# Cross-attention and a top-2 expert layer on one core: weight parts split elsewhere, gate logits in two steps, scatters with another waiting rule

### What is the reference?

```
x = x + attention(layernorm(x), ctx)       # softmax over 128 columns; skip product added
h = layernorm(x)
logits = h @ W_gate + b_gate               # 8 experts
top_idx = top_k(logits, 2)
y = relu(h @ W_e[e] + b_e[e])              # for the two chosen experts
out = x + mean(y over the two)
```

### What was edited?

The attention no longer splits weights. The gate logits are made in two products: four with the centred gate weights as the stationary side, into four groups of 32 partitions (`parts`), and one with `pick`, which adds the four groups. `place_vs` moves from VectorE to ScalarE, the second norm of the last three tiles from GpSimd to ScalarE, and the product `hi_token` from VectorE to ScalarE. Slots are found by a rounding addition in float32 in place of an integer shift. Each expert gets at least two slot tiles (`LEAST`), so there are up to 28 tiles in place of 23. A scatter waits for the third last, for the second last where its code is 1, and for the last where it is 2. Empty slots point out of bounds and are dropped, where they had been added to spare rows.

```diff
-    SLOT_TILES = MIN_TILES + E - 1
+    LEAST = 2
+    SLOT_TILES = 2 * (C * B // P) + LEAST * (E - 2)
+    GW = P // NCH
+    NRT = 3
-        HI_START, HI_WAIT, HI_ROUTE, HI_EACH = 2, 2, 20, 2
-        HI_TILES = range(1, NT - 1)
-        LO_BODIES = range(2, NT - 1)
-        LO_EARLY, LO_EACH = 10, 3
+        ACT_NORM2 = range(NT - 3, NT)
+        HI_START, HI_ROUTE, HI_GATHER, HI_EACH = 2, 12, 9, 2
+        LO_EARLY, LO_FIRST, LO_EACH = 4, 3, 2
...
             def add_rows(j):
-                if j >= 2:
-                    landed(j - 2)
+                if j >= 3:
+                    landed(j - 3)
                 if j >= 1:
                     with pool.If(clashes[j] > 0):
-                        landed(j - 1)
+                        if j >= 2:
+                            landed(j - 2)
+                        with pool.If(clashes[j] > 1):
+                            landed(j - 1)
                 pool.wait_ge(y_sb, j + 1)
                 pool.indirect_dma_start(out, bass.IndirectOffsetOnAxis(scatter_i[:, j:j + 1], 0),
-                                        ysb[:, j % NG, :], None, bounds_check=TOKENS + P - 1,
-                                        oob_is_err=True, compute_op=ALU.add).then_inc(scattered[j % NG], 16)
+                                        ysb[:, j % NG, :], None, bounds_check=TOKENS - 1,
+                                        oob_is_err=False, compute_op=ALU.add).then_inc(scattered[j % NG], 16)
...
# ScalarE
+            def norm2(t):
+                act.wait_ge(shift2_done, t - ACT_NORM2[0] + 1)
+                act.wait_ge(rows2_out[t % 2], 16 * (t // 2))
+                act.activation(xn2[:, t % 2, :], res[:, t, :], ACT.Identity, bias=shift2[:, t, 0:1],
+                               scale=rstd2[:, t, 0:1]).then_inc(xn2_late_done, 1)
+            def parts_copy(t):
+                act.wait_ge(parts_ps, t + 1)
+                act.wait_ge(logits_ps, t - 1)
+                act.copy(parts[:, t % 2, :], parts_of(t)).then_inc(parts_sb, 1)
             kv_copy(0, slice(0, 2))
+            place_vs()
             exps(0, lambda: kv_copy(0, slice(2, 4)))
...
-                if t == NT - 1:
-                    split_hi(HI_WAIT)
                 if t >= 1:
                     gate_copy(t - 1)
-                if t in HI_TILES:
-                    split_hi(1)
+                if t - 2 in ACT_NORM2:
+                    norm2(t - 2)
+            norm2(NT - 2)
             gate_copy(NT - 1)
+            parts_copy(NT - 2)
+            parts_copy(NT - 1)
+            norm2(NT - 1)
             split_hi(HI_ROUTE)
+            for t in range(NT):
+                act.wait_ge(hi_eq_done, 1)
+                act.activation(hi_token[:].rearrange("p (k t) s -> p t k s", k=TOPK)[:, t], hi_eq[:].rearrange("p (k t) s -> p t k s", k=TOPK)[:, t],
+                               ACT.Copy, scale=token_no[:, t:t + 1]).then_inc(hi_token_done, 1)
+            split_hi(HI_GATHER)
...
# VectorE
-            place_vs()
...
+            v.tensor_reduce(pick[:], ident[:].rearrange("p (c w) -> p w c", w=GW)[:, 0:E, :], AX.X, ALU.add).then_inc(pick_done, 1)
             normalise(0)
             for t in range(NT):
+                if t >= 3:
+                    parts_copy(t - 3)
...
-                if t in LO_BODIES:
-                    split_lo(1)
                 if after:
                     normalise(t + 1)
-            decide(0)
+            parts_copy(NT - 3)
+            mark_late(0)
+            name_kind(0)
             residual(NT - 1)
             stats_2(NT - 1)
             mean_var2(NT - 1)
-            split_lo(1)
+            choose(0)
...
-            chain(v.tensor_copy(slot_i[:], slot_f[:]))
-            chain(v.tensor_scalar(hi_i[:], slot_i[:], 7, None, ALU.arith_shift_right))
+            chain(v.tensor_scalar(hi_up[:], slot_f[:], 1.0 / P, ROUND, ALU.mult, ALU.add))
...
-            v.wait_ge(hi_eq_done, 1)
-            for k in range(TOPK):
-                v.tensor_tensor(hi_token[:, k * NT:(k + 1) * NT, :], hi_eq[:, k * NT:(k + 1) * NT, :],
-                                token_no[:].rearrange("p (t a) -> p t a", a=1).to_broadcast([P, NT, ST]),
-                                ALU.mult).then_inc(hi_token_done, 1)
+            chain(v.tensor_scalar(hi_off[:], hi_up[:], -ROUND, float(-P), ALU.add, ALU.mult))
...
+            chain(v.scalar_tensor_tensor(free_rows[:], ntile[:], float(P), incl[:, :, 1, NT - 1], ALU.mult, ALU.subtract))
...
+            chain(v.tensor_scalar(clash_e[:], free_rows[:], float(P), None, ALU.is_lt))
+            chain(v.scalar_tensor_tensor(clash_e[:], free_rows[:], float(2 * P), clash_e[:], ALU.is_lt, ALU.add))
...
-            v.tensor_copy(clash_i[:], clash_f[:]).then_inc(clash_done, 1)
+            chain(v.tensor_scalar(clash_near[:], clash_f[:], 2.0, 2.0, ALU.is_ge, ALU.mult))
+            v.scalar_tensor_tensor(clash_i[:, 1:ST], clash_f[:, 0:ST - 1], 1.0, clash_near[:, 1:ST], ALU.is_ge, ALU.max).then_inc(clash_done, 1)
...
# TensorE
-            def gate_logits(t):
+            def gate_parts(t):
...
                 for c in range(NCH):
-                    mm = pe.matmul(logits_of(t), resT[:, t % 2, c, :], w_centred[:, c, :], start=(c == 0), stop=(c == NCH - 1))
-                mm.then_inc(logits_ps, 1)
+                    mm = pe.matmul(parts_of(t)[c * GW:(c + 1) * GW, :], w_centred[:, c, :], resT[:, t % NRT, c, :], start=True, stop=True)
+                mm.then_inc(parts_ps, 1)
+            def gate_logits(t):
+                pe.wait_ge(pick_done, 1)
+                pe.wait_ge(parts_sb, t + 1)
+                pe.matmul(logits_of(t), parts[:, t % 2, :], pick[:], start=True, stop=True).then_inc(logits_ps, 1)
...
             def high_by_high(j, e):
-                if j < E:
-                    pe.wait_ge(hi_split, PIECES * (j + 1))
+                if j % LEAST == 0 and j < LEAST * E:
+                    pe.wait_ge(hi_split, PIECES * (j // LEAST + 1))
```

More of the change, by code:

```diff
@@ L101, in build_xattn_moe @@
         shift = sb("shift", [P, NT, 1])
+        shift2 = sb("shift2", [P, NT, 1])
         stats2 = sb("stats2", [P, 2, 6])
@@ L108, in build_xattn_moe @@
         xn2 = host("xn2", [P, 2, D])
-        resT = sb("resT", [P, 2, NCH, P])
+        resT = sb("resT", [P, NRT, NCH, P])
         w_gate = sb("w_gate", [P, NCH, E])
-        w_centred = sb("w_centred", [P, NCH, E])
+        w_centred = sb("w_centred", [P, NCH, GW])
+        pick = sb("pick", [P, E])
+        parts = sb("parts", [P, 2, P])
         ones_f = sb("ones_f", [P, P])
@@ L135, in build_xattn_moe @@
         NC = 2 * E * NT
+        ROUND = 1.5 * 2 ** 23
+        MIDDLE = (P - 1) / 2
         incl = over_at("incl", "xn", 0, [P, E, 2, NT])
@@ L146, in build_xattn_moe @@
         clash_f = sb("clash_f", [P, ST])
+        clash_near = sb("clash_near", [P, ST])
+        free_rows = sb("free_rows", [P, E])
         clash_i = sb("clash_i", [P, ST], I32)
         slot_f = sb("slot_f", [P, TOPK, NT])
-        slot_i = sb("slot_i", [P, TOPK, NT], I32)
-        hi_i = sb("hi_i", [P, TOPK, NT], I32)
+        hi_up = sb("hi_up", [P, TOPK, NT])
+        hi_off = sb("hi_off", [P, TOPK, NT])
+        iota_up = sb("iota_up", [P, ST])
         lo_h = sb("lo_h", [P, TOPK, NT], F16)
@@ L161, in build_xattn_moe @@
         empty_f = sb("empty_f", [P, ST])
-        junk_row = sb("junk_row", [P, 1])
+        no_row = sb("no_row", [P, 1])
         gather_i = sb("gather_i", [P, ST], I32)
@@ L225, in build_xattn_moe @@
         xn2_done = sem("xn2_done")
+        xn2_late_done = sem("xn2_late_done")
+        shift2_done = sem("shift2_done")
         gate_sum_ps = sem("gate_sum_ps")
@@ L230, in build_xattn_moe @@
         resT_sb = sem("resT_sb")
+        pick_done = sem("pick_done")
+        parts_ps = sem("parts_ps")
+        parts_sb = sem("parts_sb")
         logits_ps = sem("logits_ps")
@@ L262, in build_xattn_moe @@
         y_sb = sem("y_sb")
-        N_CONST = 13
+        N_CONST = 14
+        ACT_NORM2 = range(NT - 3, NT)
         HOT = NT // 2
         CHOICES = ((0, NT - 3), (NT - 3, NT))
-        HI_START, HI_WAIT, HI_ROUTE, HI_EACH = 2, 2, 20, 2
-        HI_TILES = range(1, NT - 1)
-        LO_BODIES = range(2, NT - 1)
-        LO_EARLY, LO_EACH = 10, 3
+        HI_START, HI_ROUTE, HI_GATHER, HI_EACH = 2, 12, 9, 2
+        LO_EARLY, LO_FIRST, LO_EACH = 4, 3, 2
         START_IDLE, PLACE_IDLE, VALS_IDLE, CHOICE_IDLE, ROUTE_IDLE, GATHER_IDLE, TURN_IDLE = 9, 1, 5, 6, 20, 14, 2
@@ L290, in logits_of, with logits_bank, parts_of @@
         def logits_of(t):
-            return (energy[:, 1, :] if t == NT - 1 else kv_bank if t == NT - 2 else small_bank)[:, 0:E]
+            return logits_bank(t)[:, 0:E]
+        def logits_bank(t):
+            return energy[:, 1, :] if t == NT - 1 else kv_bank if t == NT - 2 else small_bank
+        def parts_of(t):
+            return logits_bank(t)[:, P:2 * P]
         def x_ready(eng, t):
@@ L301, in store_rows @@
```

(93 more changed lines are left out.)

### What does the profiler show before the change?

The page is one execution under the profiler, slowest core; times in us unless marked ns, Lnnn a source line. Parts: engine busy times, 40 slices in busy tenths (PEclk is TensorE's granted clock), DMA queues, the critical chain, the costliest instruction groups (busy, mean ns, idle before and its releaser), DMA issues.

```text
span 152.5 us, 2939 instructions
## 1 busy us (share of the span) xinstructions
PE 132.6 (87%) x796; PEld 92.3 (61%) x796; DVE 105.5 (69%) x237; ACT 82.3 (54%) x236; POOL 90.6 (59%) x109
## 2 busy tenths in 40 slices
PE   6966999999999998996689999999999999999100
PEld 2334756646747636532268888888888888888000
DVE  0596998999999999899757999993445334442100
ACT  1359989998997983996015434342344222441100
POOL 7322449676637458500877788787887856455540
PEclk9999999999999999999999999999999999999955
DMA  3899999996311333964366587898998887768763
GB/s 84 270 374 354 387 388 384 387 393 259 142 74 64 140 130 113 274 246 142 94 182 193 151 139 140 142 149 164 163 184 164 155 156 110 77 81 121 80 73 56
DMA packets 14641, 28.12 MB, mean 184 GB/s; under 512 B 2337, under 2 KB 3361, under 8 KB 14497
## 3 DMA queue, kind: packets, MB, share of 16 engines
q0 software_dynamic: 4480, 10.49, 39.1%
q1 hardware_dynamic: 9504, 16.77, 31.2%
q10 hardware_dynamic: 640, 0.67, 1.5%
HBM read 18.49 MB, written 9.44 MB: 183 GB/s over the span
## 4 chain that ended last, share of the span: by engine, by line
PE 46%; DVE 21%; DMA 18%; issue 5%; ACT 3%; ACTq 1%; POOL 1%; POOLq 1%; DVEq 0%
PE energy L1018 24%; DMA out_dram<-ysb,scatter_i 13%; PE turned L1008 4%; PE energy L888 4%; DMA res<-in_x_dram 3%; DVE probs L598 3%; PE bank L898 3%; DVE negmax L588 3%; PE turned L907 2%; DMA xg<-normed_rows,gather_i 2%; PE bank L945 2%; DVE res L603 2%; PE bank L915 2%; DVE w_lo L686 2%; DVE stats L608 2%
## 5 line engine op out<-in xcount | busy, mean ns | idle before, releaser
L437 POOL DMA_INDIRECT out_dram<-ysb,scatter_i x20 | 32.0, 1602 | 15.0 <-ACT ysb L550 5.6
L543 ACT CAST xgT_hi<-turned 128x512 fp32r<-128x512 f32 x20 | 11.7, 587 | 35.7 <-PE turned L1008 35.7
L422 POOL DMA_INDIRECT xg<-normed_rows,gather_i x20 | 22.0, 1099 | 15.0 <-DVE gather_i L791 9.2
L815 DVE TENSOR_TENSOR ysb<-energy,b_rep 128x512 f32<-128x512 f32 x20 | 13.7, 687 | 20.5 <-PE energy L1018 20.5
L488 ACT ACTIVATE probs<-energy,negmax 128x128 f32<-128x128 f32 x64 | 22.8, 406 | 4.8 <-DVE negmax L588 4.8
L1018 PE MATMUL energy<-w_hi,xgT_hi 128*128 x80 | 23.3, 413 | 0.4 <-ACT xgT_hi L543 0.4
L1018 PE MATMUL energy<-w_hi,xgT_lo 128*128 x80 | 21.8, 394 | 0.0
L1018 PE MATMUL energy<-w_lo,xgT_hi 128*128 x80 | 21.7, 392 | 0.0
L686 DVE TENSOR_TENSOR w_lo<-w_raw,w_hi 128x512 fp32r<-128x512 f32 x32 | 21.0, 678 | 0.8 <-issue 0.8
L550 ACT ACTIVATE ysb<-ysb 128x512 f32<-128x512 f32 x20 | 12.6, 632 | 11.9 <-DVE ysb L815 11.9
L507 ACT CAST w_hi<-w_raw 128x512 fp32r<-128x512 f32 x32 | 18.3, 639 | 0.0
(11 more groups left out here) (122 smaller groups left out, 185.9 us busy)
## 6 DMA issues: line engine op xcount, KB each, us to landing
w_raw<-in_L_ffn_W_e_dram SPq DMA_DIRECT2D x8, 1024.0 KB, 12.8
out_dram<-res SPq DMA_DIRECT2D x8, 256.0 KB, 4.1
normed_rows<-xn SPq DMA_DIRECT2D x8, 256.0 KB, 2.3
b_rep<-in_L_ffn_b_e_dram SPq DMA_DIRECT2D x1, 1536.0 KB, 7.2
res<-in_x_dram SPq DMA_DIRECT2D x1, 1024.0 KB, 11.1
res<-in_x_dram ACTq DMA_DIRECT2D x2, 256.0 KB, 3.9
res<-in_x_dram SPq DMA_DIRECT2D x1, 512.0 KB, 5.8
b_rep<-in_L_ffn_b_e_dram SPq DMA_DIRECT2D x1, 512.0 KB, 3.7
```

Source lines behind the costliest of these rows:

```text
L422: pool.indirect_dma_start(xg[:, j % NX, :], None, rows2, bass.IndirectOffsetOnAxis(gather_i[:, j:j + 1], 0)).then_inc(gathered[j % NX], 16)
L437: pool.indirect_dma_start(out, bass.IndirectOffsetOnAxis(scatter_i[:, j:j + 1], 0), ysb[:, j % NG, :], None, bounds_check=TOKENS + P - 1, ...
```

### How fast was the old version?

| engine | busy us | share |
|---|---|---|
| TensorE (PE) | 132.6 | 87% |
| VectorE (DVE) | 105.5 | 69% |
| ScalarE (ACT) | 82.3 | 54% |
| GpSimd (POOL) | 90.6 | 59% |

### Did it help?

Change in run time: +0.83%.

The kernel after takes 156.26 us (median of 20 executions, 154.53 to 158.22) against 155.87 us before in the same comparison; the ratio is 1.0083, with a 95% interval of 1.005 to 1.0117. The ratio is taken over the faster executions of each kernel, so it is not that of the two medians, which is 1.0025. The kernel is slower by 0.3 to 0.8%, where 151.8 us was forecast. The profiled execution took 156.43 us, its span is 154.7 us against 152.5.

A forecast was written before the change was run, and what follows sets the result against it. VectorE and TensorE were taken as both full in the attention, and the last scatter as held by the one two back. Savings of 1.0 + 0.4 + 0.2 + 2.2 = 3.8 us off 155.61 gave 151.8 us, range 149.6 to 154.0.

The forecast's parts named there:

- The last scatter starts 2.2 us sooner with three in flight: End: the last scatter, waiting for the one two back, would start at about 143.5 instead of 145.69 us, saving 2.2 us.
- And with it the end: End of the kernel: the 2.2 us won at the last scatter's start was counted in full off the total time.
- The attention gains 1.0 us: Attention: taking weight splitting off VectorE saves 1.0 us, not the 1.8 leaving VectorE, since TensorE soon becomes the limit.
- The copy of the gate parts takes 0.25 to 0.3 us: Attention, VectorE: a copy of 128x128 gate parts replaces a 0.59 us subtraction per body, estimated at 0.25 to 0.3 us.
- The start gains 0.4 us: Start, between statistics and row maxima: placing two small weights on ScalarE instead of VectorE leaves the chain, saving 0.4 us.
- The routing gains 0.2 us: Routing: token product to ScalarE and one conversion gone, against a longer comparison and one more operation, net 0.2 us saved.
- ScalarE comes 1.5 us late to the token products, and a further tile is used: 157.8 us: Strongest slower case: ScalarE 1.5 us late in routing, one more expert tile costing 2.9 us; slower by over 1% given 0.04.

### Why was the prediction wrong?

The forecast was 151.8 us; the kernel took 156.26, against 155.87 before. The main cause is the end, where the forecast put no price on the slot tiles that are not used. The change gives each expert at least two slot tiles, so 28 tiles are walked in place of 23, with 20 used as before. GpSimd passes the eight unused ones after its last scatter, at 0.70 us or more each, and begins its closing drain (its last step before the barrier that ends the program) at 151.1 us in place of 147.6; the drain takes 3.3 us from there. With GpSimd's loop alone ended at the twentieth tile, the kernel took 152.6 us, 0.986 of the kernel before, 3.7 us less than with the eight turns and within the range that was forecast. With eight unused tiles in the kernel before, and nothing else changed, the time from its last scatter to its end grew from 6.8 to 9.6 us. So the 2.9 us lost behind the last scatter outweigh the 1.8 us by which it starts sooner.

The Trainium skill has pieces of this price. Its page "Runtime: NRT & Kernel Launch", section "Instruction fetch mechanics", puts the loads with which the runtime fills registers at about 200 ns each; in this trace GpSimd's load of a code takes 290 ns in the median. Its page "Advanced Engine Details and Errata", section "Control Flow Timing", puts a compare-and-branch at about 108 ns; here it is 45 ns, and the measurement decides. Load and branch together are about half of an unused tile's 0.70 us; register arithmetic takes another 147 ns, and some 0.2 us stands in no record.

Point by point:

- *The last scatter starts 2.2 us sooner with three in flight.* Right in its mechanism, and 0.4 us too large: the scatter started 0.79 us after its rows were ready, in place of 2.56, so 1.8 us came.
- *And with it the end.* This is the step that failed. The forecast took the stretch behind the last scatter, 6.8 us, as fixed. It named the twenty tiles in use and priced a further used tile, but put no price on the unused ones. That stretch grew to 9.7 us with the change, and shrank to 5.5 us with GpSimd's unused tiles taken away. At 5.5 us it is shorter than before: GpSimd then has no unused tile to pass, and the last scatter landed in 3.6 us, where it took 4.9 us in the kernel before.
- *The attention gains 1.0 us.* It gained 0.2. This term was too large. Its bodies did get shorter: from the third tile's energies (the first products of a tile's attention) to the sixth's it is 17.39 us where it was 17.96. But most of this went again at the end: from the sixth tile's energies to the count of rows per expert (`incl`) it is 28.6 us against 28.2. On the last tile VectorE copies the gate parts of the sixth tile, which TensorE makes late, and marks late rows before it adds the residual; so the residual came late. With the residual first, and two of ScalarE's norms put later, the count came 1.0 us sooner, but those norms then made ScalarE late for the token products (`hi_token`), and the kernel took 157.69 us. The two readings, the chain before:

```profile
18.03 1.09 PE energy L888 x16
...
35.99 1.14 PE energy L888 x16
...
64.20 0.43 DVE incl L747
```

and the chain after, where the residual stands behind the parts:

```profile
19.87 1.09 PE energy L942 x16
...
37.26 1.14 PE energy L942 x16
...
59.23 0.29 DVE parts L756
59.52 0.16 DVE late L693 x2
...
59.89 0.61 DVE res L658
...
65.87 0.43 DVE incl L803
```

- *The copy of the gate parts takes 0.25 to 0.3 us.* Right: 282 ns.
- *The start gains 0.4 us.* Not seen in the profiled execution: the second tile's energies start at 13.14 us, before at 12.82. The row maxima now wait for TensorE instead of VectorE's small copies, and the clock was at 0.74 in 5 to 7 us. With the last tile's order changed, where the clock stayed at 1.00 up to there, these energies started at 12.49, 0.3 us sooner than before. One execution each does not settle the size.
- *The routing gains 0.2 us.* Right to within 0.2: from the first scan to the first gather it is 7.83 us, before 8.19, so 0.4 us came.
- *ScalarE comes 1.5 us late to the token products, and a further tile is used: 157.8 us.* Neither happened in this kernel: ScalarE came 0.15 us after the comparison, and twenty tiles are used. Yet ScalarE had next to nothing to spare there.

The profiled executions also differ by 1.5 us of half clock near 15 us, which need not be the change's: the kernel before, with nothing but more slot tiles, showed the same fall (0.53 and 0.61 in 13 to 17 us). The Trainium skill says in "TensorE: Matmul & The Clock Gate", section "What's actually happening", that a clock gate follows how busy TensorE has been; the trace agrees so far that the fall to 0.50 came after 2.33 us of idle time. But the length of this one idle time does not decide: the clock stayed at 1.00 after 2.11 us in the kernel before and after 2.38 us in the kernel after with the last tile's order changed, and fell after 2.12 us in the kernel before with more slot tiles.

### What carries over to other kernels?

Price the work that is *not* done: a loop to a bound that the data seldom reaches costs its register load and branches for each unused turn, 0.70 us here, and on the engine that issues the last transfer those turns lie behind it, on the end of the span. When a forecast moves the last transfer, follow each engine's queue on to the closing barrier, where records of drains show who comes last, even if no busy record stands there. And where two chains meet level, as VectorE's and ScalarE's did in the routing, 0.15 us apart, do not pay for a gain on one with work on the other. With the residual first and two of ScalarE's norms later, VectorE won 1.0 us, but ScalarE took 3.0 us longer to come to its casts, and the kernel was slower.

### What did the runs show of the hardware?

GpSimd's drain at the end is not free as the others' are (7 to 17 ns in the kernel after). In four kernels where GpSimd came to it after the last scatter had landed it took 3,335 ns each time, from its start; in the two where it came before the landing it ended 1.5 us after SyncE saw the landing (5,490 and 4,641 ns long).

The last scatter, which now drops its empty rows, lands sooner. Its time from issue to landing in us, after:

```profile
DMA to landing us min/median/max: 3.8/3.8/3.8
```

and before:

```profile
DMA to landing us min/median/max: 4.9/4.9/4.9
```

It was 3.6 to 3.8 us in the four kernels with the new scatter and 4.6 and 4.9 in the two with the old one; no run changes the dropping alone. The dropped rows are still packets, but small ones: the queue of the indirect transfers has 4,480 packets in both kernels and moved 9.44 MB in place of 10.49, while the packets under 512 bytes, of all queues, rose by 512, from 2,337 to 2,849. That is one for each empty slot (20 tiles of 128 less 2,048 rows).
